# Shift on VectorE, sums in the r phase, and x loads and key stores issued by ScalarE in an RWKV layer

**Profiler page.** How to read it: one execution, slowest core, us unless ns; L and a number is a source line. 1 busy time by engine, 2 the same in 40 slices (tenths; PEclk the granted TensorE clock), 3 DMA queues, 4 the chain that set the end, 5 groups by cost and what they waited for, 6 DMA issues and landing times.

```text
span 2888.7 us, 46783 instructions; the slowest of 8 cores (2856.0 to 2888.7 us)
## 1 busy us (share of the span) xinstructions
PE 2577.4 (89%) x16756; PEld 1684.2 (58%) x16896; DVE 1358.3 (47%) x1984; ACT 824.5 (29%) x1222; POOL 307.3 (11%) x760
## 2 busy tenths in 40 slices
PE   3777888468898888899999999999999999999998
PEld 1333433246666666677544344487777777777775
DVE  3466767367787787845244433422222222222222
ACT  5345454235555555554100000011101111100110
POOL 3223233101111111100000000000000000000000
PEclk8899999789999999999999999999999999999999
DMA  9844544865454555566599887671111111111110
GB/s 192 202 157 163 186 167 161 181 179 177 159 183 155 164 180 174 183 168 165 173 245 252 241 242 234 198 138 38 37 37 45 62 41 37 38 37 45 45 51 30
DMA packets 276597, 401.57 MB, mean 139 GB/s; under 512 B 51088, under 2 KB 153488, under 8 KB 276368
## 3 DMA queue, kind: packets, MB, share of 16 engines
q1 hardware_dynamic: 242064, 327.27, 35.7%
q0 software_dynamic: 25088, 46.14, 10.2%
q10 hardware_dynamic: 9216, 25.17, 2.3%
HBM read 276.87 MB, written 159.38 MB: 151 GB/s over the span
## 4 chain that ended last, share of the span: by engine, by line
PE 58%; DMA 13%; DVE 9%; issue 8%; ACT 6%; POOL 4%; SPq 1%; DVEq 0%; ACTq 0%; POOLq 0%
PE psum L1215 23%; PE psum L1229 11%; PE psum L1087 10%; PE psum L796 7%; DMA w_d<-arena 4%; DMA arena<-w_d 3%; PE psum L469 2%; DVE arena L251 2%; DMA y_tm<-arena 2%; DMA arena<-fk_d 2%; PE psum L812 1%; PE psum L832 1%; DMA arena<-x 1%; POOL arena L364 1%; DVE arena L872 1%
## 5 line engine op out<-in xcount | busy, mean ns | idle before, releaser
L1215 PE MATMUL psum<-arena 128*128 128x256 bf16 x6144 | 674.8, 273 | 4.1 <-DVE arena L1118 4.1
L1215 PEld LDWEIGHTS psum<-arena 128*128 128x128 bf16 x6144 | 601.9, 98 | 77.9 <-issue 4.5
L796 PE MATMUL psum<-arena 128*128 128x256 bf16 x4096 | 486.7, 281 | 29.7 <-DVE arena L872 29.6
L796 PEld LDWEIGHTS psum<-arena 128*128 128x128 bf16 x4096 | 412.4, 101 | 95.1 <-issue 33.5
L1087 PE MATMUL psum<-arena 128*128 128x512 bf16 x1882 | 423.0, 385 | 26.8 <-DMA arena<-fk_d 19.0
L469 PE MATMUL psum<-arena 128*128 128x512 bf16 x1501 | 357.7, 393 | 32.8 <-ACT arena L575 11.5
L1247 DVE SCALAR_TENSOR_TENSOR arena<-psum,arena 128x512 bf16<-128x512 f32 x192 | 132.9, 692 | 506.2 <-PE psum L1215 502.0
L1241 ACT ACTIVATE arena<-psum 128x512 bf16<-128x512 f32 x192 | 114.6, 597 | 841.8 <-PE psum L1215 841.8
L1087 PEld LDWEIGHTS psum<-arena 128*128 128x128 bf16 x1920 | 189.4, 99 | 260.4 <-issue 41.0
L1229 PE MATMUL psum<-arena 128*128 128x512 bf16 x1504 | 329.8, 379 | 1.7
L469 PEld LDWEIGHTS psum<-arena 128*128 128x128 bf16 x1536 | 153.8, 101 | 216.9 <-issue 59.4
(11 more groups left out here) (94 smaller groups left out, 2004.0 us busy)
## 6 DMA issues: line engine op xcount, KB each, us to landing
arena<-x SPq DMA_DIRECT2D x96, 512.0 KB, 7.4
w_d<-arena SPq DMA_DIRECT2D x192, 256.0 KB, 2.3
arena<-w_d SPq DMA_DIRECT2D x64, 768.0 KB, 6.2
fk_d<-arena SPq DMA_DIRECT2D x128, 256.0 KB, 6.3
arena<-fk_d SPq DMA_DIRECT2D x32, 1024.0 KB, 8.7
x_tm<-arena SPq DMA_DIRECT2D x32, 512.0 KB, 6.3
arena<-x_tm SPq DMA_DIRECT2D x32, 512.0 KB, 7.2
y_tm<-arena ACTq DMA_DIRECT2D x32, 512.0 KB, 6.9
```

The source lines that it names most:

```text
L796: ins = e.matmul(fkb[2 * (g % 2) + j // 2][:, :, j % 2, :], fwk_sb[g][:, kc, j * 128:j * 128 + 128], mk2[i % 2][:, kc, :], start=(kc == 0) ...
L1215: ins = e.matmul(bank[2 * (n % 2) + w][:, 256 * j:256 * j + 256], (wg_sb, wu_sb)[w][:, kc, hc * 128:hc * 128 + 128], yf[i % 2][:, kc, :], ...
```

**Timings so far.**

| | before |
|---|---|
| time, median of 3 (lowest to highest) | 2888.46 us (2886.33 to 3129.55) |
| profiled execution: its time, its span | 2890.3 us, 2888.7 us |
| TensorE / VectorE / ScalarE / GpSimd busy | 89% / 47% / 29% / 11% |

**Task.**

```python
xn = layer_norm(x); lx = time_shift(xn)
k, v, r = ((xn * m + lx * (1 - m)) @ w for m, w in (...))
out = wkv(exp(time_decay), time_first, k, v)          # recurrence over time, kept stable by a running maximum
x = x + (out * sigmoid(r)) @ w_output
xn2 = layer_norm(x); lx2 = time_shift(xn2)
fk = (xn2 * fmk + lx2 * (1 - fmk)) @ f_w_key          # 1024 -> 4096
fr = (xn2 * fmr + lx2 * (1 - fmr)) @ f_w_recept
x = x + sigmoid(fr) * (square(relu(fk)) @ f_w_value)
x = layernorm(x0 + x)                                  # x0: the layer's input
x = layernorm(x + (silu(x @ w_gate.T) * (x @ w_up.T)) @ w_down.T)
```

**Change tried.**

- Attention: -M = HEAD - max(maximum, B) is made by VectorE in one operation (`a_shift`) in place of two on GpSimd; the product with v of pair n comes after the shift of pair n + 1 in VectorE's list (`a_times_v`). All four pairs of sums of a block are in the r phase two blocks ahead (before: two in the r phase, two in the next k/v phase). The x loads of the blocks from the second on are issued by ScalarE.
- Key stage: ScalarE issues the stores of x1 (`x_tm`), of the squared keys (two groups behind) and of the receptance (`sfr_tm`). GpSimd copies the last column of `xn2` at the head of an iteration.
- Value stage: a tile's key load is issued one tile earlier in SyncE's list, the load of `sfr_tm` earlier within the tile.

```diff
 a_gpsimd, per pair:
-                e.tensor_scalar(nM2[i % 2][:, oc:oc + 1], mx2[i % 2][:, oc:oc + 1],
-                                B2[i % 2][:, oc:oc + 1], -HEAD, ALU.max, ALU.add
-                                ).then_inc(A_nm, 1)
-                e.wait_ge(A_nm, 2 * n + 1)
-                e.tensor_scalar(nM2[i % 2][:, oc:oc + 1], nM2[i % 2][:, oc:oc + 1], -1.0, None,
-                                ALU.mult).then_inc(A_nm, 1)
                 e.tensor_scalar(B2[(i + 1) % 2][:, oc:oc + 1], mx2[i % 2][:, oc:oc + 1],
                                 Bt[:, oc:oc + 1], None, ALU.max).then_inc(A_bm, 1)
-                if oc == 1 and i < NA - 1:
-                    a_factors(e, 2 * (i + 1) + 1)
...
             if i < NA - 2:
                 a_factors(e, 2 * (i + 2))
+                a_factors(e, 2 * (i + 2) + 1)
 a_vector:
+    def a_shift(e, i, oc):
+        n = 8 * i + oc
+        e.wait_ge(A_mm, 24 * i + 2 * oc + 1)
+        e.reduce_max(mx2[i % 2][:, oc:oc + 1], bank[(24 * i + 2 * oc) % 6], AX.X).then_inc(A_km, 1)
+        if oc == 0 and i >= 1:
+            e.wait_ge(A_bm, 8 * i)
+            e.wait_ge(A_mb, 3 * i)
+        e.wait_ge(A_km, n + 1)
+        e.scalar_tensor_tensor(nM2[i % 2][:, oc:oc + 1], mx2[i % 2][:, oc:oc + 1],
+                               B2[i % 2][:, oc:oc + 1], head_t, ALU.max, ALU.subtract,
+                               reverse1=True).then_inc(A_nm, 1)
...
-                e.reduce_max(mx2[i % 2][:, oc:oc + 1], bank[(24 * i + 2 * oc) % 6],
-                             AX.X).then_inc(A_km, 1)
+                a_shift(e, i, oc)
+                if oc >= 1:
+                    a_times_v(e, i, oc - 1)
 a_sync and a_scalar:
-            if i < NA - 2:
-                a_x_load(e, i + 2)          # SyncE
...
                 a_evac(e, i + 1, 7)
+                if i < NA - 2:
+                    a_x_load(e, i + 2)      # ScalarE
...
                 if i < NA - 1:
-                    if oc == 0:
-                        a_sums(e, i + 1, 2)
-                    elif oc == 1:
-                        a_sums(e, i + 1, 3)
-                        a_apply(e, i + 1, 0)
-                    elif oc == 2:
-                        a_apply(e, i + 1, 1)
-                    elif oc == 3:
-                        a_apply(e, i + 1, 2)
-                        a_apply(e, i + 1, 3)
+                    if oc < 4:
+                        a_apply(e, i + 1, oc)
...
-                if oc in (3, 6) and i < NA - 2:
-                    a_sums(e, i + 2, oc // 4)
+                if oc % 2 == 1 and i < NA - 2:
+                    a_sums(e, i + 2, oc // 2)
 c_gpsimd, per iteration:
+            if i < NC - 1:
+                e.wait_ge(C_mx, 8 * i + 8)
+                e.tensor_copy(xn2[:, :, 0:1], xn2[:, :, 256:257]).then_inc(C_cy, 1)
             if v < NU:
                 w_init(e, v)
                 w_carry(e, v)
...
                 w_carry(e, v + 2)
-            if i < NC - 1:
-                e.wait_ge(C_mx, 8 * i + 8)
-                e.tensor_copy(xn2[:, :, 0:1], xn2[:, :, 256:257]).then_inc(C_cy, 1)
 c_relu (ScalarE):
                      AF.Relu).then_inc(C_re, 1)
+        if n >= 2:
+            c_fk_store(e, (n - 2) // 8, (n - 2) % 8)
 p_sync:
         for q in range(NQ):
+            if 2 <= q + 1 < NQ:
+                p_fk_load(e, q + 1)
...
             if q >= 2:
-                p_fk_load(e, q)
                 e.wait_ge(P_v, 6 * (q - 1))
             e.dma_start(sq[s], x1_tm[r, :]).then_inc(P_s[s], 16)
+            e.dma_start(sfq[s], sfr_tm[r, :]).then_inc(P_r[s], 16)
```

More of the change, by code:

```diff
@@ L94, in build @@
     cab = f32v(400, DC, 2)
-    Bt, dM = f32v(416, 8), f32v(424, 8)
+    Bt, dM, head_t = f32v(416, 8), f32v(424, 8), f32v(472, 1)
     bst = [f32v(432 + 16 * j, 12) for j in range(2)]
@@ L194, in ini_gpsimd @@
         e.memset(B2[0], -1e30).then_inc(ini_pool, 1)
+        e.memset(head_t, HEAD).then_inc(ini_pool, 1)
         e.memset(xn[:, :, 0:1], 0.0).then_inc(A_cy, 1)
@@ L200, in ini_gpsimd @@
         e.dma_start(w_sb["r"], wr_h.rearrange("(c p) o -> p c o", p=128)).then_inc(w_r, 16)
-        e.wait_ge(ini_pool, 4)
+        e.wait_ge(ini_pool, 5)
     def ini_scalar(e):
@@ L300, in a_sync @@
         a_x_load(e, 0)
-        a_x_load(e, 1)
         for i in range(NA):
@@ L345, in a_gpsimd @@
         a_factors(e, 2)
+        a_factors(e, 3)
         e.dma_start(wo_sb, wo_h.rearrange("(c p) o -> p c o", p=128)).then_inc(w_o, 16)
@@ L409, in a_carry_ln @@
     def a_carry_ln(e, i):
-        e.wait_ge(A_nm, 16 * i + 16)
+        e.wait_ge(A_nm, 8 * i + 8)
         if i >= 2:
@@ L485, in a_mix, with a_times_v @@
                                xn[:, dc, 0:512], ALU.mult, ALU.add).then_inc(done, 1)
+    def a_shift(e, i, oc):
[9 more added lines that the diff above has]
+                               reverse1=True).then_inc(A_nm, 1)
+    def a_times_v(e, i, oc):
+        n = 8 * i + oc
+        e.wait_ge(A_mm, 24 * i + 2 * oc + 2)
+        e.wait_ge(A_d2, n + 1)
+        if n >= 2:
+            e.wait_ge(A_ov[n % 2], 16 * (n // 2))
+        e.scalar_tensor_tensor(dvs[n % 2], bank[(24 * i + 2 * oc + 1) % 6], 1.0, d2s[n % 2],
+                               ALU.mult, ALU.mult).then_inc(A_dv, 1)
     def a_vector(e):
         e.wait_ge(ini_par, 16)
+        e.wait_ge(ini_pool, 5)
         e.wait_ge(ini_act, 4)
@@ L496, in a_vector @@
             for oc in range(DC):
-                n = 8 * i + oc
-                e.wait_ge(A_mm, 24 * i + 2 * oc + 1)
-                e.reduce_max(mx2[i % 2][:, oc:oc + 1], bank[(24 * i + 2 * oc) % 6],
-                             AX.X).then_inc(A_km, 1)
+                a_shift(e, i, oc)
+                if oc >= 1:
+                    a_times_v(e, i, oc - 1)
                 if oc < 4:
@@ L516, in a_vector @@
                         w_ratio(e, u + 1)
[L517 to L522, removed]
                 if oc >= 5 and i < NA - 1:
                     a_delta(e, i + 1, 2 * oc - 9)
+            a_times_v(e, i, DC - 1)
             if i < NA - 1:
@@ L584, in a_scalar @@
             a_evac(e, 0, dc)
-        for q in range(2):
+        a_x_load(e, 1)
+        for q in range(4):
             a_sums(e, 1, q)
@@ L590, in a_scalar @@
                 n = 8 * i + oc
-                e.wait_ge(A_nm, 2 * n + 2)
+                e.wait_ge(A_nm, n + 1)
                 if n >= 2:
@@ L677, in c_sync @@
         c_y_load(e, 1)
-        c_x1_store(e, 0)
-        c_x1_store(e, 1)
         for i in range(NC):
@@ L690, in c_sync @@
                     c_x_load(e, 3)
-                c_x1_store(e, 2 * i + 2)
-                c_x1_store(e, 2 * i + 3)
             if i == NC - 1:
@@ L695, in c_sync @@
                 p_fk_load(e, 1)
-            c_fk_store(e, i, 0)
             if v < NU:
@@ L699, in c_sync @@
                 w_load(e, v + 2)
-            c_fk_store(e, i, 1)
-            c_fk_store(e, i, 2)
             if v < NU:
@@ L711, in c_sync @@
                     c_x_load(e, 2 * i + 5)
-            for g in range(3, 6):
-                c_fk_store(e, i, g)
             if v < NU:
@@ L717, in c_sync @@
                     w_load(e, v + 4)
[L718 to L723, removed]
     def wkv_parts_stored(e):
@@ L942, in c_sums @@
         ln_sums(e, st2[i % 2], q, x1t[k % 3], n2t[q], C_st, 2 * k)
+        c_x1_store(e, k)
     def c_apply(e, i, q):
@@ L966, in c_relu, with c_fr_store @@
                      AF.Relu).then_inc(C_re, 1)
+        if n >= 2:
+            c_fk_store(e, (n - 2) // 8, (n - 2) % 8)
+    def c_fr_store(e, i, q):
+        r = 256 * i + 128 * q
+        e.wait_ge(C_sg, 4 * i + 2 * q + 2)
+        e.dma_start(sfr_tm[r:r + 128, :], sfs[q]).then_inc(C_ro[q], 16)
     def c_scalar(e):
@@ L1001, in c_scalar @@
                                  AF.Sigmoid).then_inc(C_sg, 1)
+                if q == 1:
+                    c_fr_store(e, i, 0)
             if w:
                 w_recip(e, v + 3)
+            c_fr_store(e, i, 1)
+        c_fk_store(e, NC - 1, 6)
+        c_fk_store(e, NC - 1, 7)
     fkq = [bf16v(X0 + 2048 * j, FC, 128) for j in range(2)]
@@ L1046, in p_sync @@
             e.dma_start(y1q[s], x_h[r, :]).then_inc(P_x[s], 16)
-            e.dma_start(sfq[s], sfr_tm[r, :]).then_inc(P_r[s], 16)
     def p_gpsimd(e):
```

**After the run.** Change in run time: -2.8%.

The changed kernel takes 0.9721 of the time of the kernel before (95% interval 0.9706 to 0.9736). The profiled execution's span fell from 2888.7 to 2803.7 us.

What follows compares the result with a forecast made beforehand. TensorE was not taken as the attention limit: it waited for ScalarE's late normalisation, itself held by stores behind x loads. 2888 - 49 (attention) - 36 (key) - 12 (value) = 2791, stated as 2795 us; range 2745 to 2850.

Steps and rivals of the forecast that it cites:

- attention term: Attention stage: earlier normalisation returns most of TensorE's 8.1 us wait, about 7 us for each of seven blocks, 49 us.
- key term: Key stage: earlier GpSimd copy ends TensorE's 2.7 us evacuation wait; 3 us for each of twelve iterations, 36 us.
- value term: Value stage: key loads issued one tile earlier cut TensorE's 19.0 us wait for them; 12 us taken.
- way to the other side: Key stores and x loads: 1 us waits in 128 groups eat the gains, about 2920 us; slower by over 2%: 0.03.

**Why the time was right, and its terms were not.**

**The time.** 2795 us were forecast, 2745 to 2850 us as the range, faster by over 2%; the kernel takes 0.9721 of the time before, 2806 us from 2886. That the sum held is luck: an attention term that was 18 us too small and a key term that was 36 us too large partly cancelled.

**The main cause.** -M left GpSimd's list. Before, VectorE found a maximum, GpSimd made -M in two operations, ScalarE took the exponential, and VectorE, in order, stood at the product with v until it was there. GpSimd had the normalisation factors of the next block in the same list, and those wait for ScalarE's sums. So the shift came late, with it the exponential, and with that everything behind it in VectorE's and ScalarE's lists, the normalisation for which TensorE's transposes waited among it. With -M on VectorE but the product with v in its own pair again, and all else changed, the time was 0.9723 of before, the full gain; with -M on GpSimd and the product a pair later 0.9799; with both undone and all else changed 0.9913. The attention stage fell from 597.5 to 530.8 us by the whole change, to 593.2 us without the shift, to 556.0 us with the shift but the old sums and loads. VectorE's wait for the exponential, before (140 to 460 us) and after (140 to 436 us):

```profile
DVE arena L521 <- ACT arena L595: 67.9, 26, 7.3
```

```profile
DVE arena L498 <- ACT arena L605: 3.2, 2, 2.7
```

Of the 67.9 us, 44.5 us stood at the first and third pairs of the blocks, where the factors are ahead of the shift in GpSimd's list, and 23.3 us at the fifth to seventh pairs, where no factors are ahead of it.

**The attention term.** I gave 49 us to an earlier normalisation because sums left the k/v phase and x loads left SyncE's queue, and called the shift a help. The wait read for it was real. The transposes' wait for the normalisation in the same stretches, before and after:

```profile
PE psum L455 <- ACT arena L561: 54.1, 6, 10.0
```

```profile
PE psum L447 <- ACT arena L570: 9.6, 6, 2.5
```

The step that failed is what caused it: the chain was followed back to ScalarE's late normalisation and its wait for stores, and not to GpSimd. ScalarE's exponentials waited 111.6 us for GpSimd between 140 and 460 us, against 31.8 us for the stores. But the size of that line is no price either: after the change the same exponentials wait 85.2 us for VectorE's shift, in a stage that is 66.7 us shorter.

```profile
ACT arena L595 <- POOL arena L368: 111.6, 43, 6.1
```

```profile
ACT arena L605 <- DVE arena L488: 85.2, 37, 6.2
```

With the shift left on GpSimd, sums and loads are worth 4.3 us: the factors then hold up the first shift of a block for longer (in one block VectorE stood 8.6 us there, before 5.7 us). Once the shift is off GpSimd they are worth 25.2 us (556.0 to 530.8). The size was 66.7 us where 49 were forecast: each of four blocks in the middle became 11.2 us shorter, not 7, and over the seven it is 9.5 us on the mean. In those four TensorE's idle time fell by 9.3 us per block, and its busy time by 1.9 us, with a granted clock of 0.99 in place of 0.91, for which the forecast had no term. The Trainium skill, "DMA: Bandwidth & Descriptors", section "Issuing engines are not separate DMA queues", says that issuing from several engines saves only the time of issuing. Here the landing of the key stores, which moved from SyncE's queue to ScalarE's, fell from 6.3 to 3.1 us, which is more than that. For the r stores nothing was shown: ScalarE's wait for them was 40.6 us with the loads on SyncE and the sums split, and 14.6 us with the whole change, but the sums that moved into the r phase fill part of that time.

**The key term.** I counted 36 us because TensorE waited 2.7 us per iteration for an evacuation behind GpSimd's copy. The wait vanished, and the stage took 784.4 us in place of 784.6. The step that failed is to price TensorE's wait at all: the iteration did not wait for TensorE. VectorE's list ran 51.7 us from one iteration's scan to the next one's before and 51.5 us after, with 41.2 us busy and the same three waits in both (3.5 us for the recurrence load, 2.8 us for a relu, 1.8 us for the reciprocal). TensorE's idle time was slack that mostly moved to other lines. With the copy put back the stage took 789.0 us, 4.6 us more, where kernels with the same key stage differ by up to 4.9 us; taking 31 us of work off VectorE shortened it by 15.9 us. So VectorE's list is a large part of what sets the stage. The other half came back as longer waits of VectorE: 5.4 us more for ScalarE's relu, 7.6 us for key stores and 2.6 us for recurrence loads. What sets those is not settled.

**The value term.** 12 us were forecast, for the wait for key loads alone, and 13.5 came, but not from that wait alone. As the mean of the eight cores it fell from 19.1 to 14.3 us, and on two cores it rose (12.2 to 18.5 and 12.3 to 14.1 us). Short waits of TensorE for VectorE in this stage, 4.4 us on the mean, are gone, and TensorE's busy time fell by 3.5 us on the mean. No run changed this stage alone, so the causes are not shown, and that the term came out is in part luck. The wait for key loads did not vanish: a load can start only when the tile two before it has freed its buffer, and on the slowest core loads after those of the first tiles took up to 16.3 us to land, before the change up to 11.2 us; a tile takes 14.5 us.

**The way to the other side.** Key stores issued two groups late were feared to cost 1 us in each of 128 groups. VectorE's wait for them was 3.1 us in all before and 6.7 us after; they landed in 3.1 us in place of 6.3. ScalarE stood only 2.1 us for x loads between 140 and 436 us, and 6.7 us in five blocks while it issued them.

**Left open.** Sums and x loads were only tried together, so how the 25.2 us split between them is not known. Nor was -M tried on GpSimd with the factors behind it, so how much of the gain comes from the factors and how much from the way over two GpSimd operations is not separated.

**What to carry to other kernels.**

When an engine that waits is itself late because of another, follow the chain through every engine before pricing a step: here the wait named the normalisation, and the cause was a tiny operation on another engine, whose list also held work that waits for something else. A wait of an engine is worth time only if the engine that paces the stage has it too; compare the pacing engine's period before counting. In this kernel a short step between two engines cost least on the engine that made its input.

**What the runs showed of the hardware.**

The same 128x1 operation took very different times on GpSimd. Between 140 and 460 us before the change the first of the two for -M took 291 ns at least, 590 ns in the median and 1579 ns at most; on VectorE the one that replaces both takes 220 ns in the median. In order of time, from the kernel before (GpSimd, then VectorE):

```profile
274.56 1.58 POOL L364 TENSOR_SCALAR arena<-arena 128x1 f32<-128x1 f32 x1 [4.33 <-DVE arena L499]
276.30 0.96 POOL L368 TENSOR_SCALAR arena<-arena 128x1 f32<-128x1 f32 x1 [0.16 <-POOL arena L364]
...
310.35 0.30 POOL L364 TENSOR_SCALAR arena<-arena 128x1 f32<-128x1 f32 x1 [0.24 <-POOL arena L359]
...
274.31 0.68 DVE L477 SCALAR_TENSOR_TENSOR arena<-arena 128x512 f32<-128x512 f32 x1
274.91 2.34 DVE L251 TENSOR_TENSOR_SCAN arena<-arena 128x513 f32<-128x513 f32 x2
...
312.10 0.69 DVE L521 SCALAR_TENSOR_TENSOR arena<-psum,arena 128x512 f32<-128x512 f32 x1 [5.72 <-ACT arena L595]
```

The two slow ones, on line 364 and 368, end at 276.14 and 277.26 us, the second together with the pair of scans (277.25 us); the fast one, at 310.35 us, ran while VectorE stood still. The Trainium skill, "SBUF — State Buffer", section "SBUF: two separate sides", says that VectorE and GpSimd share a pair of ports as an exclusive lock, which a VectorE operation with two SBUF inputs holds for its whole length; these rows agree with it.

Stores that left the queue of the loads landed sooner here: moved from SyncE's queue to ScalarE's, the key stores went from 6.3 to 3.1 us, and those of x1 from 6.3 to 3.8 us, while the DMA share of the stage stayed about the same (0.53 and 0.51 in the key iterations above). What stayed with SyncE did not gain: the stores of `w_d` went from 2.3 to 3.0 us, and x loads took 8.3 us on either queue in place of 7.4.
